# Weight splits ahead of scatters in an expert stage, and denominators by ones-matmuls in the last attention unit

**Trace summary.** One profiled execution on the slowest core, in us unless ns is written; L12 is line 12 of the kernel. 1 busy time (PEld: TensorE's weight loads), 2 busy tenths in 40 slices (PEclk: granted clock), 3 DMA queues, 4 the chain that ended last, 5 costly groups with the idle time before them and its releaser, 6 DMA issues.

```text
span 1197.8 us, 22168 instructions
## 1 busy us (share of the span) xinstructions
PE 1089.8 (91%) x7853; PEld 725.1 (61%) x7853; DVE 1009.6 (84%) x1778; ACT 657.0 (55%) x1259; POOL 559.3 (47%) x557
## 2 busy tenths in 40 slices
PE   5799999999999999999999999989868996899985
PEld 3555555655555565555556555545328986899984
DVE  6698999899799989979998997889895765888774
ACT  4555556655455665545566554435454663566661
POOL 6332475343347534333763434257642545555551
PEclk9899999999999999999999999989898998999997
DMA  6000010000001000000100005011334323354343
GB/s 174 34 10 10 18 36 19 10 10 10 10 19 36 19 10 10 10 10 19 36 19 10 11 10 181 10 37 55 125 116 141 107 107 121 129 171 165 109 143 129
DMA packets 59187, 72.03 MB, mean 60 GB/s; under 512 B 11579, under 2 KB 52167, under 8 KB 59080
## 3 DMA queue, kind: packets, MB, share of 16 engines
q1 hardware_dynamic: 55704, 62.09, 16.5%
q0 software_dynamic: 3360, 8.53, 2.0%
q10 hardware_dynamic: 16, 0.00, 0.0%
HBM read 54.84 MB, written 16.54 MB: 60 GB/s over the span
## 4 chain that ended last, share of the span: by engine, by line
PE 61%; DVE 12%; POOL 12%; issue 8%; ACT 4%; DMA 1%; SPq 1%; POOLq 0%; DVEq 0%; ACTq 0%
PE pv L1778 14%; PE sc L1764 13%; PE kv L1709 5%; PE kv L1711 4%; PE kv L1710 4%; DVE acc L1138 4%; POOL acts L751 4%; PE tr L1750 3%; POOL tokens_y L739 3%; PE sc L1709 3%; PE mi L1709 2%; PE mi L1710 2%; PE mi L1711 2%; PE sc L1711 2%; PE sc L1710 2%
## 5 line engine op out<-in xcount | busy, mean ns | idle before, releaser
L908 ACT ACTIVATE prob<-sc 128x1024 f32<-128x1024 f32 x256 | 249.3, 1028 | 212.6 <-PE sc L1764 212.1
L683 POOL TENSOR_TENSOR rot_s<-k_raw,sinb 128x256 f32<-128x256 f32 x128 | 106.3, 830 | 381.0 <-ACT k_raw L854 381.0
L1778 PE MATMUL pv<-prob,val 128*32 128x512 f32 x2048 | 249.6, 605 | 6.3 <-DVE recip L1157 3.3
L1123 DVE TENSOR_SCALAR prob<-prob 128x1024 f32<-128x1024 f32 x256 | 185.1, 738 | 39.1 <-ACT prob L908 37.2
L1764 PE MATMUL sc<-q_hid,w2all 64*128 64x512 f32 x1536 | 216.2, 414 | 0.0
L1138 DVE TENSOR_TENSOR acc<-acc,prob 128x1024 f32<-128x1024 f32 x128 | 204.9, 1622 | 0.0
L1764 PEld LDWEIGHTS sc<-q_hid,w2all 64*128 64x128 f32 x1536 | 136.9, 188 | 105.6 <-issue 56.8
L687 POOL TENSOR_TENSOR rot_c<-rot_c,rot_s 128x256 f32<-128x256 f32 x128 | 112.4, 878 | 49.3 <-DVE rot_c L1112 34.1
L1778 PEld LDWEIGHTS pv<-prob,val 128*32 128x32 f32 x2048 | 56.8, 110 | 117.6 <-issue 91.3
L1709 PE MATMUL kv<-w2all,acts 128*128 128x512 f32 x256 | 115.8, 452 | 6.1 <-DVE rot_c L1112 4.6
L1711 PE MATMUL kv<-w2all,acts 128*128 128x512 f32 x256 | 104.0, 406 | 0.0
(11 more groups left out here) (297 smaller groups left out, 2435.9 us busy)
## 6 DMA issues: line engine op xcount, KB each, us to landing
prob<-in_L_ffn_w SPq DMA_DIRECT2D x18, 1024.0 KB, 5.2
slots_x<-lat_r SPq DMA_DIRECT2D x1, 5016.0 KB, 18.1
rows<-slots_x SPq DMA_DIRECT2D x19, 264.0 KB, 5.6
rows<-in_ctx SPq DMA_DIRECT2D x32, 128.0 KB, 2.1
w_raw<-in_L_xattn_Wq SPq DMA_DIRECT2D x16, 256.0 KB, 2.7
w_raw<-in_L_xattn_Wo SPq DMA_DIRECT2D x64, 64.0 KB, 2.0
acc<-in_L_ffn_w SPq DMA_DIRECT2D x16, 256.0 KB, 3.1
val<-in_L_ffn_w SPq DMA_DIRECT2D x7, 512.0 KB, 4.0
```

Of the source, the lines that this page charges most:

```text
L683: g.tensor_tensor(rot_s[:].rearrange("p (h a c) -> p h a c", h=4, a=2), kh[:, :, ::-1, :], sinb[:, t].unsqueeze(1).to_broadcast([P, 4, 2, ...
L908: a.activation(prob[:, s % 2, i, :], sc[i][:], ACT.Exp, scale=DH ** -0.5).then_inc(exp_done[i], 1)
L1123: v.tensor_scalar(prob[:, s % 2, i, :], prob[:, s % 2, i, :], EXP_LOW, EXP_HIGH, ALU.max, ALU.min).then_inc(clamped[i], 1)
L1778: last = mm(pv[g * 32:(g + 1) * 32, :], val[:, u % 2, 2 * c + i, at:at + 32], prob[:, s % 2, i, h * N:(h + 1) * N], start=c == 0 and i == ...
```

**Old kernel.**

| what | value |
| --- | --- |
| median of 3 runs | 1195.31 us (1195.07 to 1196.26) |
| the profiled execution | 1199.74 us, span 1197.8 us |
| TensorE matmul (PE) busy | 1089.8 us, 91% |
| VectorE (DVE) busy | 1009.6 us, 84% |
| ScalarE (ACT) busy | 657.0 us, 55% |
| GpSimd (POOL) busy | 559.3 us, 47% |
| chain that ended last, largest shares | PE 61%, DVE 12%, POOL 12%, issue 8% |
| mean granted TensorE clock | 0.968 |

**Computes.**

```python
def attention(lat, ctx):           # per batch
    q, k, v = lat @ Wq, rope(ctx @ Wk), ctx @ Wv
    attn = clip(q @ k.T * 64 ** -0.5, -11.0, 11.0)
    attn = softmax(attn, axis=-1)
    return (attn @ v) @ Wo + bo

def experts(x):
    logits = x @ wr + br
    topk_vals, topk_idx = top_k(logits, 2)
    gates = softmax(topk_vals)
    h = gelu(einsum('nd,edh->enh', x, w1) + b1[:, None, :])
    y = einsum('enh,ehd->end', h, w2) + b2[:, None, :]
    c = einsum('eh,ehd->ed', gelu(b1), w2) + b2
    return einsum('nk,nkd->nd', gates, y_sel - c[topk_idx] + c.sum(axis=0))

x = x + tanh(g_xattn) * attention(layernorm(x), ctx)
x = x + tanh(g_ffn) * experts(layernorm(x))
```

**Change tried.** In the job loop, ScalarE rounds the four quarters of the next job's first-layer weights at the hidden blocks 1, 2 and 3, and the first quarter already at block 7 of the job before; GpSimd splits all four and then does its scatters. In the last attention unit VectorE makes no sums: ones-matmuls on TensorE over the clamped exponentials of each step accumulate the denominators. All ten weight pieces are split by VectorE, and come through five buffers in place of three, the two halves of the freed `acc` among them. Job 1's weights come into the freed `val`. `hidden(0)` is issued before the last values, and the projection of the last unit is moved. Scatters, row statistics and routing in the last batch are spread over other steps, the split of the output weights moves to the next unit's first step, and the last loads and stores are divided between the queues of SyncE and ScalarE.

```diff
-        hb = [sc[0][:, 0:N], sc[0][:, N:2 * N], kv[:], pv[:]]
+        hb = [kv[:], sc[0][:, 0:N], sc[0][:, N:2 * N], pv[:]]
...
+        SCATTERS_AT = {SCATTER + 1 + k: (2 * k, 2 * k + 2) for k in range(7)}
+        SCATTERS_AT.update({3 * STEPS: (14, 18), 3 * STEPS + 1: (18, 21), 3 * STEPS + 2: (21, 24)})
...
-        ROUNDS_AT = ((), (), (0, 1), (2,), (3, 4), (5,), (6, 7), (8, 9))
-        POOL_PIECES = (0, 2, 3, 5, 6, 8)
-        DVE_PIECES = (1, 4, 7, 9)
+        LOADS_AT = ((1, 2), (3, 4), (5,), (6, 7), (), (8,), (9,), ())
+        ROUNDS_AT = ((0,), (1, 2), (3, 4), (5,), (6,), (7,), (8,), (9,))
+        RAW_OF = (0, 1, 2, 3, 4, 0, 1, 2, 0, 1)
...
         def piece_raw(piece):
-            return temp if piece % 3 == 2 else wraw[:, piece % 3 * 1024:(piece % 3 + 1) * 1024]
+            i = RAW_OF[piece]
+            return (temp, acc[:, 0, :], acc[:, 1, :], wraw[:, 0:1024], wraw[:, 1024:2048])[i]
...
+        def is_direct(b, u):
+            return b == B - 1 and u == UNITS - 1
...
# GpSimd, after attention
             for job in range(1, JOBS):
                 for chunk in range(4):
                     w1_low(job, chunk)
-                    if chunk == 1:
-                        for n in range(*LATE_SCATTERS.get(job, (0, 0))):
-                            scatter_late(n)
-                    if chunk == 2 and job > 1:
-                        scatter_y(job - 2)
-                    if job == LATE and chunk == 3:
-                        rows_scale(EARLY, B * NT)
+                for n in range(*LATE_SCATTERS.get(job, (0, 0))):
+                    scatter_late(n)
+                if job > 1:
+                    scatter_y(job - 2)
+                if job == LATE:
+                    rows_scale(EARLY, B * NT)
...
# ScalarE, job loop
-                if job + 1 < JOBS and m % 2 == 0:
-                    w1_round(job + 1, m // 2)
-                if n == 1:
+                if job + 1 < JOBS and m < 4 and (m or job == 0):
+                    w1_round(job + 1, m)
+                if job + 2 < JOBS and m == 7:
+                    w1_round(job + 2, 0)
+                if n == 0:
                     o_round(B - 1, PAIRS - 1)
...
# VectorE
             def sums(b, u, s, i):
                 c, q = s % CH, pair_no(b, u * 2 + s // CH)
-                if c == 0:
+                if c == 0 or is_direct(b, u):
                     return
...
-                if last and u == UNITS - 1 and s:
+                if is_direct(b, u) and 0 < s < STEPS - 1:
                     for piece in ROUNDS_AT[s - 1]:
-                        if piece in DVE_PIECES:
-                            piece_low(piece)
+                        piece_low(piece)
...
# TensorE
+            def direct(b, u, s):
+                c, p = s % CH, u * 2 + s // CH
+                if c == 0:
+                    pe.wait_ge(den_turned, pair_no(b, p))
+                    if p == PAIRS - 2:
+                        pe.wait_ge(rot1, B * BS)
+                for i in range(2):
+                    for g in range(4):
+                        half, h = g // 2, g % 2
+                        at = h * N + half * QH
+                        last = mm(den_bank(b, p)[g * 32:(g + 1) * 32, 0:QH], ones[:, 0:32], prob[:, s % 2, i, at:at + QH],
+                                  start=c == 0 and i == 0, stop=c == CH - 1 and i == 1)
+                if c == CH - 1:
+                    last.then_inc(den_ready, 1)
...
-            denominators(B - 1, PAIRS - 1)
-            pe.wait_ge(p_lowp, 1)
-            pe.wait_ge(p_lowd, 1)
-            for n in range(3):
-                hidden(n)
-            pe.wait_ge(p_lowp, len(POOL_PIECES))
-            pe.wait_ge(p_lowd, len(DVE_PIECES))
+            attention(before, step)
+            hidden(0)
+            values(B - 1, UNITS - 1, STEPS - 1)
+            direct(B - 1, UNITS - 1, STEPS - 1)
+            hidden(1)
+            hidden(2)
...
-                if n == 4:
-                    pe.wait_ge(s_ready, 2)
+                if n == 2:
                     project(B - 1, UNITS - 1, 0)
-                    project(B - 1, UNITS - 1, 1, tr)
+                    project(B - 1, UNITS - 1, 1, pv)
```

More of the change, by code:

```diff
@@ L329, in flamingo_kernel @@
         w_low = sem("w_low")
-        ld_p = [sem(f"ld_p{i}") for i in range(3)]
+        ld_p = [sem(f"ld_p{i}") for i in range(5)]
         p_high = sem("p_high")
-        p_lowp = sem("p_lowp")
-        p_lowd = sem("p_lowd")
+        p_low = sem("p_low")
         h_mm = sem("h_mm")
@@ L393, in piece_of, with hidden_bank @@
                 return w1_of(0, piece, part)
-            at = (piece - KT) // 2 * 4096 + part * 2048 + (piece - KT) % 2 * 1024
+            at = (piece - KT) * 2048 + part * 1024
             return w2all[:, at:at + 1024]
+        def hidden_bank(n):
+            return sc[1][:, N:2 * N] if n in (3, 7) else hb[n % 4]
         def w1_of(job, k, part):
@@ L405, in w2_of, with den_bank @@
         def w2_of(e, m, part):
-            return w2all[:, bass.ds(e * 4096 + (part * MT + m) * D, D)]
+            return w2all[:, bass.ds(e * 4096 + (m // 4 * 2 + part) * 1024 + m % 4 * D, D)]
         def expert_of(job):
             return owner[0:1, job:job + 1] if job < OPEN else owner2[0:1, job - OPEN:job - OPEN + 1]
+        def is_direct(b, u):
+            return b == B - 1 and u == UNITS - 1
+        def den_bank(b, p):
+            return kv if b == B - 1 and p == PAIRS - 2 else mi
         def scatter_row(j):
@@ L529, in step @@
                                  blank.unsqueeze(1).to_broadcast([P, JOBS * TS // P, REC])).then_inc(slots_clear, 16)
+                if last and i == 3 * STEPS - 3:
+                    sp.wait_ge(r_owned, 1)
+                    expert[0] = sp.value_load(owner[0:1, 0:1], min_val=0, max_val=E - 1)
+                    load_piece(0, expert[0])
                 if last and u == UNITS - 1:
[L532 to L535, removed]
+                    for piece in LOADS_AT[s]:
                         load_piece(piece, expert[0])
@@ L606, in load_last @@
                     sp.wait_ge(y_done[1], 32 * (JOBS // 2))
[L607 to L610, removed]
+                at = (B - 1) * N + i * P
+                sp.dma_start(rows[:, i, 0:D], ys_d[at:at + P, :]).then_inc(ld_z[i], 16)
             attention(before, step)
-            load_weights(1)
             load_weights(2)
-            sp.wait_ge(c_ready, B * ST)
+            sp.wait_ge(rot, B * BS)
             sp.dma_start(b2_rows, b_2[:]).then_inc(ld_b2, 16)
@@ L619, in _ @@
             for k in range(JOBS):
-                if k and k + 2 < JOBS:
-                    load_weights(k + 2)
                 if k + 2 < JOBS:
                     load_slots(k + 2)
+                if k + 3 < JOBS:
+                    load_weights(k + 3)
                 if 6 <= k < 13:
@@ L633, in _ @@
                 load_last(i)
-            for i in range(NT):
+            for i in range(0, NT, 2):
                 sp.wait_ge(z_took, 2 * i + 2)
@@ L793, in step @@
                 make = not (last and u == UNITS - 1)
-                if last and SCATTER <= i < 3 * STEPS:
-                    for n in range(2):
-                        scatter((i - SCATTER) * 2 + n)
+                if last:
+                    for n in range(*SCATTERS_AT.get(i, (0, 0))):
+                        scatter(n)
+                if u == 0 and s == STEPS - 1 and not is_first(b, u):
+                    loop_scale(b)
                 if make:
@@ L806, in step @@
                     lat_scale(b + 1)
-                if u == 0 and s == STEPS - 1 and not is_first(b, u):
-                    loop_scale(b)
+                if s == 0 and not is_first(b, u):
+                    wo_low(*((b, u - 1) if u else (b - 1, UNITS - 1)))
+                if is_direct(b, u) and s == WO_AT + 1:
+                    wo_low(b, u)
                 if last and i == STEPS:
@@ L906, in exps @@
                 c, q = s % CH, pair_no(b, u * 2 + s // CH)
-                wait(act, summed[i], q * 3 + (-1, 0, 1, 1)[c])
+                if not (is_direct(b, u) and s > 1):
+                    wait(act, summed[i], q * 3 - 1 if c == 0 else q * 3 if c == 1 else q * 3 + 1)
                 a.activation(prob[:, s % 2, i, :], sc[i][:], ACT.Exp, scale=DH ** -0.5).then_inc(exp_done[i], 1)
@@ L933, in piece_round @@
             def piece_round(piece):
-                act.wait_ge(ld_p[piece % 3], 16 * (piece // 3 + 1))
+                act.wait_ge(ld_p[RAW_OF[piece]], 16 * piece_turn(piece))
                 a.activation(piece_of(piece, 0), piece_raw(piece), ACT.Copy).then_inc(p_high, 1)
@@ L992, in step @@
                     a.activation(f_tmp[:, 0:EARLY, :], f_logit[:, 0:EARLY, :], ACT.Exp).then_inc(f_exp, 1)
-                if last and i == BS - 1:
-                    slots_round(0)
-                if last and u == UNITS - 1:
+                if is_direct(b, u):
                     for piece in ROUNDS_AT[s]:
                         piece_round(piece)
```

(73 more changed lines are left out.)

75 lines of the change are left out of this document (40 added, 35 removed).

**Outcome.** New time over old: 0.9525, so faster.

The changed kernel takes 1137.61 us (median of 4 runs, 1135.98 to 1140.97) against 1195.19 us before: a ratio of 0.9525 with a 95% interval of 0.9497 to 0.9554, or 57.6 us less. The prediction said 1162 us with a range down to 1148, so the direction was right and the size was not: the gain is 1.7 times the 33 us forecast. The runs further down were timed beside runs of their own of the kernel before, with medians of 1196.30 us (the first three and the one with the denominators) and 1196.79 us (the other three); a difference of theirs to 1137.61 us holds 1 to 2 us of such drift; the ratios are free of it.

The account below looks back on a forecast made before the run. It took TensorE's waits for GpSimd's split to bound the expert tiles, with VectorE limiting the gain, and VectorE to hold up the last attention unit. 1195.3 - 19 - 13 - 1 = about 1162 us, range 1148 to 1179.

Parts of the forecast that it names:

- Where the wait is and that it goes: Expert tiles: TensorE stood still 11.4 us in 100 at seven boundaries for GpSimd's weight split; that wait should vanish.
- What the loop gives: Expert tiles: about 1.33 us at each of 18 boundaries makes 24 us, taken as 19 us.
- VectorE limits the gain: Expert tiles: VectorE is busy 44.5 of 50 us beside TensorE's 45.1, so 19 us was taken, not 24.
- Setting aside the longest wait: Expert tiles: the 3.4 us wait was left out, giving about 8.0/6 = 1.33 us a boundary.
- The last unit: Last attention unit: TensorE idles 14.7 us, held up by VectorE; dropped sums and earlier weights should give 13 us.
- The clock that was to stay up: Last attention unit: part of the 13 us was to come through a clock that stays up; one idle stretch had 0.77.
- Attention ahead of the last unit: Three batches and units 0 to 2 of the last batch: no term in the sum, forecast 0.
- The end: Last loads and stores: dividing them may give 1 us.
- The way to a slower kernel: Last unit and tiles: VectorE falls behind with ten pieces, crowded rounding delays gelus; near 1202 us, chance of slower 0.04.

Follow-up runs that it names:

- the first three: Changed kernel with the job loop put back on both engines, 1183.95 us; with only GpSimd's scatters put back, 1161.0 us; with only ScalarE's rounding put back, 1178.99 us.
- the one with the denominators: Kernel before, with only the last attention unit's VectorE sums replaced by ones-matmuls over the exponentials: 1188.62 us, ratio 0.9918.
- the other three: Changed kernel with job loop and SyncE's order undone, 1161.65 us; with the output weights' split put back, 1145.76 us; with normalisation in one step, 1141.37 us.

**Why the prediction was wrong.**

The kernel went from 1195.19 to 1137.61 us, where 1162 us was forecast. The main cause of the gain is the job loop: TensorE no longer waits at a tile's start for GpSimd's low parts of the weights, 29.2 us over the expert stage before and nothing now, and a steady tile takes 11.95 us in place of 13.41. With the loop's order on ScalarE, GpSimd and SyncE put back and everything else changed, the kernel took 1161.65 us, 24.0 us more. The second cause is attention ahead of the last unit (18.2 us), the third the last unit (13.9 us). Two steps of the forecast failed: a limit by VectorE that cut the gain of the loop, and attention ahead of the last unit, which had no term at all.

- **Where the wait is and that it goes: right.** The forecast read from the waits that TensorE lost 11.4 us in 100 at seven tile boundaries to GpSimd's split. With the loop put back the same 11.4 us in seven waits came back, and in the changed kernel there is none. It is a joint effect of two orders: in tiles without constants, putting back only the scatters cost up to 1.15 us a tile, only the late rounding 0.6 to 0.95, both 1.5 to 2.0.
- **What the loop gives: too small, 19 forecast and 26.9 measured.** The step that failed was "VectorE limits the gain", read from its 44.5 of 50 us busy; it cut 24 us to 19. Even as it stood that share gives a tile of no less than 13.41 x 44.5 / 50 = 11.9 us, which is the tile that was measured, so the cut did not follow. And the share was not all work: the constants' instruction took 1065 ns before and 483 ns in the changed kernel, the same 128x256 operation, because it mostly no longer runs beside a split on GpSimd. VectorE is busy 37.1 of 50 us now, with more tiles in the window. In a steady tile TensorE alone sets the time: 48 matmuls of the hidden blocks, 48 of the outputs and 4 transposes, starting 0.12 us apart, are 12.0 us. Setting aside the longest wait (3.4 us) was a second cut: the tiles with late scatters held such waits, up to 6.0 us, and they went too (tile 7 fell from 17.10 to 11.95 us). Against that, tile 8 rose from 15.12 to 18.24 us, and TensorE's waits for VectorE in the stage rose from 2.6 to 13.0 us. In all, TensorE's waits fell by 20.4 us; the other 6.3 us are less busy time, of which 4.7 came back with the loop put back.
- **The last unit: right in mechanism and size, 13 forecast and 13.9 measured.** VectorE held it up with its sums. With the denominators made from the exponentials, and no other part of the change, the kernel before became 12.0 us shorter in this unit; VectorE's busy time there fell from 58.6 to 35.7 us. What the five buffers and the pieces moved to VectorE add was not tried by itself. The size is partly luck, as the same unit took 45.0 to 48.7 us in runs that leave it as changed. The clock that was to stay up did so: 0.93 in the unit in place of 0.90, and 1.00 in place of 0.88 in the two tiles behind it.
- **Attention ahead of the last unit: not counted at all, 18.2 us.** This is the larger part of the miss. The forecast's sum has no term for the moved split of the output weights, scale and normalisation, and gives no reason for that. But in each batch the step into unit 1 held a stall: 8.25 us in place of 6.66 in the first batch, 10.29 and 9.34 in place of 6.67 in the next two; the steps into units 2 and 3 held smaller ones, 1.2 us a batch. With only the split of the output weights put back, the three batches took 7.7 us more, with only the normalisation put back into one step 3.5 us more, of 13.1. The 5.1 us in the last batch's units 0 to 2, where scatters, statistics and routing moved too, were not taken apart; the largest step there fell from 12.45 to 7.21 us.
- **The end: 1 us forecast, 0.2 measured.** The divided loads and stores hardly matter: other runs that have them took 16.6 to 17.1 us there, about the 16.9 of before. The 1.6 us before the first exponential have no cause shown here; other runs that leave that stage as changed had 48.5 to 49.5 us there, and one that leaves it as before had 45.8 against 49.6, so chance from run to run is enough.
- **The way to a slower kernel did not open.** The fear was that VectorE, with all ten weight pieces, falls behind in the last unit, and that rounding crowded into the first blocks delays every tile. VectorE took all ten pieces and was busy 36.4 of the unit's 48.7 us, and steady tiles became shorter. The danger lay elsewhere: the changed order of SyncE's loads relies on early splits. With late splits under it the kernel took 1183.95 us, 22.3 more than with both orders put back, because the constants' transfers stood behind a load that waited for GpSimd.

**What to carry to other kernels.**

A busy share of VectorE isn't all work where GpSimd runs beside it: compare the mean of one instruction with its shortest, and count only the shortest as work. Then turn the share into a time per tile before taking it for a limit. For each piece of work that a diff moves, look at the steps on both sides of its old place, once per loop, however full the slices look: here a stall of 2.4 us lay in a slice of 30 us marked 9. And before undoing or adding one part of a reordering, follow the queue that issues the transfers: here a load that waited held up the small ones behind it.

**What the runs showed of the hardware.**

Some of VectorE's operations stretch until the operation of GpSimd beside them ends. In the kernel before, the timeline of a tile has these rows:

```profile
1054.17 1.30 POOL L751 TENSOR_TENSOR acts<-prob,acts 128x512 fp32r<-128x512 f32 x1 [1.54 <-ACT acts L931]
...
1054.50 0.99 DVE L1565 TENSOR_TENSOR r_keep<-rows,k_raw 128x16 f32<-128x16 f32 x1
```

An operation on 16 columns took 0.99 us and ended at 1055.49 us, 0.02 us after GpSimd's. Of the 19 in the stage, 11 took 0.99 to 1.00 us beside a split and each ended within 0.04 us of it; beside a scatter of GpSimd's alone, or beside nothing, the same operation took 0.16 us. Which operations stretch can be read too. The one above works on two tensors in SBUF. The 79 in this stage that form `q_hid` from a tensor in PSUM and one in SBUF took 470 to 485 ns each beside a split, as they do alone. The effect goes both ways: GpSimd's split of the output weights took 2.07 us on average from 92 to 670 us before, and 1.40 us in the changed kernel, where it starts a step later. The Trainium skill, in "GPSIMD Engine Reference", section Key points, says that GpSimd shares its SBUF interfaces with VectorE and contends with instructions that have two SBUF inputs or run in a two-port mode. These rows agree; the constants' instruction (1065 against 483 ns) is one with two SBUF inputs. The clamp of 128x1024, with one, stretched as well (2.87 us against 0.69); whether it runs in a two-port mode no view here shows.

TensorE's matmuls of 256 columns start 0.12 us apart at a granted clock of 1.00, for as long as nothing waits, as the timeline after shows:

```profile
1022.01 0.28 PE L1740 MATMUL kv<-acts,q_hid 128*128 128x256 f32 x1
1022.13 0.28 PE L1741 MATMUL kv<-acts,wq 128*128 128x256 f32 x1
1022.25 0.28 PE L1739 MATMUL kv<-acts,q_hid 128*128 128x256 f32 x1
```

The Trainium skill, in "TensorE: Matmul & The Clock Gate", section "Wait — 56ns, not 53.3ns?", gives the columns divided by 2.4 GHz plus about 2.5 ns for back-to-back matmuls, which would be 109 ns here (an estimate from that page). The trace has 120 ns, and the measurement decides; what the other 11 ns are was not tried.
